# A graph layer with its preparation shared between VectorE and ScalarE, and no barrier ahead of the loop

**Profiler page.** One profiled execution on the slowest core, in us unless ns is written; L12 is line 12 of the kernel. 1 busy time (PEld: TensorE's weight loads), 2 busy tenths in 40 slices (PEclk: granted clock), 3 DMA queues, 4 the chain that ended last, 5 costly groups with the idle time before them and its releaser, 6 DMA issues. The chain is left out here.

```text
span 846.0 us, 31757 instructions
## 1 busy us (share of the span) xinstructions
PE 740.0 (87%) x9961; PEld 554.5 (66%) x9962; DVE 788.3 (93%) x1346; ACT 700.9 (83%) x1669; POOL 477.4 (56%) x472
## 2 busy tenths in 40 slices
PE   1467869999999999999999999999999999999984
PEld 0345647776777767776777677677767777767763
DVE  8999969999999999999999999999999999999863
ACT  0037748999999999999999999999999999999765
POOL 7966675575567557556656655754754755640000
PEclk9878989999999999999999999999999999999998
DMA  2234588888898888878889878888898887987552
GB/s 62 73 115 120 129 196 169 191 192 174 191 208 182 199 194 181 196 178 194 191 170 201 193 174 192 184 195 184 179 198 184 191 189 173 205 185 137 95 115 53
DMA packets 290133, 142.27 MB, mean 168 GB/s; under 512 B 267808, under 2 KB 267936, under 8 KB 290084
## 3 DMA queue, kind: packets, MB, share of 16 engines
q1 hardware_dynamic: 222820, 103.15, 54.5%
q0 software_dynamic: 16464, 25.72, 14.3%
q10 hardware_dynamic: 50800, 12.80, 6.7%
HBM read 114.67 MB, written 26.89 MB: 167 GB/s over the span
## 5 line engine op out<-in xcount | busy, mean ns | idle before, releaser
L498 POOL DMA_INDIRECT XA<-in_x,idx x392 | 427.1, 1090 | 241.5 <-DMA idx<-in_src 128.4
L890 PE MATMUL pT<-RM,MM 128*64 128x192 f32 x1568 | 201.6, 335 | 5.1 <-DVE Z L791 4.9
L890 PE MATMUL pT<-RF,MU 128*64 128x192 f32 x1568 | 196.6, 328 | 0.0
L890 PEld LDWEIGHTS pT<-RM,MM 128*64 128x64 f32 x1568 | 106.0, 138 | 86.6 <-issue 75.9
L926 PE MATMUL pY<-WN,shared 128*64 128x64 f32 x3136 | 112.9, 225 | 42.6 <-ACT shared L1013 42.6
L926 PEld LDWEIGHTS pY<-WN,shared 128*64 128x64 f32 x3136 | 99.4, 138 | 56.4 <-ACT shared L1013 56.4
L934 PE MATMUL pQ<-XT,QW 128*128 128x512 f32 x196 | 113.3, 661 | 15.8 <-DVE MM L774 15.7
L774 DVE TENSOR_TENSOR_SCAN MM<-EM,MM,pQ 128x512 f32<-128x512 bf16 x98 | 124.8, 1274 | 1.2 <-ACT SQ L960 1.1
L890 PEld LDWEIGHTS pT<-RF,MU 128*64 128x64 f32 x1568 | 115.2, 138 | 14.2
L779 DVE TENSOR_TENSOR_SCAN SS<-EM,SS,SQ 128x512 f32<-128x512 bf16 x98 | 123.7, 1262 | 0.0
L1035 ACT ACTIVATE shared<-shared,rsd 128x64 f32<-128x64 f32 x392 | 104.3, 338 | 21.7 <-issue 16.9
(11 more groups left out here) (212 smaller groups left out, 997.9 us busy)
## 6 DMA issues: line engine op xcount, KB each, us to landing
EM<-mask_scratch SPq DMA_DIRECT2D x98, 512.0 KB
win_all<-row_scratch SPq DMA_DIRECT2D x784, 29.8 KB
row_scratch<-R SPq DMA_DIRECT2D x98, 136.0 KB, 6.4
XT<-in_edge_attr POOLq DMA_DIRECT2D x49, 256.0 KB, 3.9
shared_x<-in_x SPq DMA_DIRECT2D x48, 256.0 KB
out<-shared ACTq DMA_DIRECT2D x48, 256.0 KB
XA<-in_x,idx POOLq DMA_INDIRECT x392
idx<-in_src SPq DMA_DIRECT2D x25, 8.0 KB, 2.2
```

The source lines that it names most:

```text
L498: pool.indirect_dma_start(out=XA[t.slot][:, k, :], out_offset=None, in_=x[:, :], in_offset=bass.IndirectOffsetOnAxis(ap=idx[:, t.slot, k:k ...
L890: mm(T[at:at + HALF, k, 0:3 * F], of[t.slot][:, k * P + at:k * P + at + HALF], w[:, :, :].rearrange("p a b -> p (a b)"), start=(k % (K // ...
```

**Starting point.**

| what | value |
|---|---|
| time, median of 3 | 848.75 us (848.24 to 851.39) |
| profiled execution | 847.66 us, its span 846.0 us |
| busy share of the span | DVE 93%, PE 87%, ACT 83%, POOL 56% |
| DVE busy in 160 to 400 us | 234.53 of 240.00 us |
| DVE busy in 20 to 40 us | 18.22 of 20.00 us |
| ACT busy in 20 to 40 us | 0.00 of 20.00 us |
| DVE busy in 100 to 120 us | 12.38 of 20.00 us |
| first scan of DVE (group 0, step 2) starts at | 51.41 us |

**Reference program.**

```
# x, edge_attr: (50000, 64); src, dst: 50000 edges, sorted by dst; the weights W_*, b_* are small
e = edge_attr @ W_e + b_e
m = concat([x[dst], x[src], e]) @ W_pre + b_pre
deg = segment_sum(1, dst);  degc = max(deg, 1)
mean, var = segment mean and variance of m by dst
std = sqrt(relu(var) + EPS)
mx, mn = segment_max(m, dst), segment_min(m, dst)    # 0 where a node has no edge
aggr = concat([mean, std, mx, mn])
avg_log = mean(log(deg + 1));  log_deg = log(degc + 1)
out = concat([x, aggr, aggr * (log_deg / avg_log), aggr * (avg_log / log_deg)])
out = (out @ W_post + b_post) @ W_lin + b_lin
return layernorm(x + out)
```

**Patch.** ScalarE takes over the copies of weights into doubled form, out of PSUM and with a changed sign, the 16 planes of `oh_b` that DVE made (each in two passes, Square of the distance and Relu of one minus it; four planes ahead of the loop and four in each of steps 0, 1 and 2), the two products `esc` and the three copies `esc_t`. DVE keeps the 25 planes of `oh_a`, now in step 0. POOL's 16 planes stay as they are. The three bf16 parts of the bias lie on partitions 0, 32 and 64 of a zeroed tile, and the matmul that adds them reads 65 partitions. `prep_done` is gone: each wait is for its own data. The histogram moves from step 2 to step 3. The diff, cut:

```diff
-HIST = 2
+HIST = 3
+ACT_DIGITS = (4, 4, 4, 4)
...
-        ones_b = sb("ones_b", [3, G], bf16)
+        ones_b = sb("ones_b", [2 * 32 + 1, HALF], bf16)
...
-        bias3 = sb("bias3", [3, 3, F], bf16)
+        split_in = sb("split_in", [1, 3, F])
+        split_hi = sb("split_hi", [1, 3, F], bf16)
...
+                each(V.memset(bias3[:, :, :], 0.0))
+                each(V.memset(LF[:, :], 0.0))
+                each(V.memset(LFq[F:P, :], 0.0))
...
-                each(V.tensor_copy(W11[:, 0:F], WPRE[:, 0, :]))
-                each(V.tensor_copy(W11[:, F:P], WPRE[:, 0, :]))
-                each(V.tensor_copy(W33[:, 0:F], WPRE[:, 2, :]))
-                each(V.tensor_copy(W33[:, F:P], WPRE[:, 2, :]))
-                link(V.tensor_copy(bpost_b[:, :], bpost_c[:, :].broadcast_to([F, P])))
-                mark(weights_doubled)
+                dve.wait_ge(s_d, seen[0])
...
-                dve.wait_ge(weights_turned, 1)
-                each(V.tensor_copy(WPT[0], pT[0:F, 0, 0:3 * P].rearrange("p (a b) -> p a b", a=3)))
-                each(V.tensor_copy(WPT[1], pT[0:F, 1, 0:3 * P].rearrange("p (a b) -> p a b", a=3)))
-                each(V.tensor_copy(WP0T[:, :], pN[0:F, 0, 0:F]))
-                for h in range(2):
-                    each(V.tensor_copy(WET[:, h * F:h * F + F], pN[0:F, 0, F:2 * F]))
-                    link(V.tensor_copy(LM[:, h * F:h * F + F], pN[:, 0, 2 * F:3 * F]))
-                link(V.memset(LF[:, :], 0.0))
-                link(V.tensor_copy(LF[0:F, :], LM[0:F, :]))
-                mark(turned_copied)
...
+                dve.wait_ge(folded_copied, 1)
+                V.tensor_tensor(WN1[0:F, :], pN[0:F, 0, 0:F], ident_c[:, :], ALU.add).then_inc(folded_copied, 1)
...
-                dve.wait_ge(weights_folded, 1)
-                for u in range(3):
-                    each(V.tensor_copy(RF[:, u, :], pT[:, 0, 2 * u * F:(2 * u + 1) * F]))
-                    link(V.tensor_copy(RMp[:, u, :], pT[:, 0, (2 * u + 1) * F:(2 * u + 2) * F]))
-                each(V.tensor_copy(RM[0:F, :, :], RMp[0:F, :, :]))
-                each(V.tensor_scalar(RM[F:P, :, :], RMp[F:P, :, :], -1.0, None, ALU.mult))
-                each(V.tensor_tensor(WN1[0:F, :], pN[0:F, 0, 0:F], ident_c[:, :], ALU.add))
-                each(V.tensor_copy(QW[0:F, 0:F], WPRE[:, 1, :]))
-                each(V.tensor_scalar(QW[0:F, F:P], WPRE[:, 1, :], -1.0, None, ALU.mult))
-                each(V.tensor_copy(QW[F:P, 0:F], pN[F:P, 0, F:2 * F]))
-                each(V.tensor_scalar(QW[F:P, F:P], pN[F:P, 0, F:2 * F], -1.0, None, ALU.mult))
-                link(V.tensor_tensor(q_bias[:, :], pN[:, 0, 2 * F:2 * F + 1], bpre_c[:, :], ALU.add))
-                each(V.memset(LFq[F:P, :], 0.0))
-                each(V.tensor_copy(LMq[:, :], q_bias[:, :].broadcast_to([P, 3])))
-                link(V.tensor_copy(LFq[0:F, :], q_bias[0:F, :].broadcast_to([F, 3])))
-                mark(folded_copied)
+                link(V.reciprocal(tmp[:, :], log_deg[:, :]))
+                mark(scalars_inverse)
                 dve.wait_ge(avg_done, 1)
-                link(V.tensor_scalar(avg[:, 0:1], pX[:, 0:1], 1.0 / N, None, ALU.mult))
+                link(V.tensor_scalar(avg[:, 0:1], pY[:, 0:1], 1.0 / N, None, ALU.mult))
                 link(V.reciprocal(avg[:, 1:2], avg[:, 0:1]))
-                link(V.tensor_scalar(avg[:, 2:3], avg[:, 1:2], LN2, None, ALU.mult))
+                mark(avg_ready)
+                each(V.tensor_scalar(avg[:, 2:3], avg[:, 1:2], LN2, None, ALU.mult))
                 link(V.tensor_scalar(avg[:, 3:4], avg[:, 0:1], 1.0 / LN2, None, ALU.mult))
-                link(V.reciprocal(tmp[:, :], log_deg[:, :]))
-                dve.wait_ge(node_weights_folded, 1)
-                each(V.tensor_copy(WN1[F:P, :], pT[F:P, 0, 0:F]))
-                each(V.tensor_copy(WN2[0:F, :], pT[0:F, 0, F:2 * F]))
-                each(V.tensor_copy(WN2[F:P, :], pT[F:P, 0, 2 * F:3 * F]))
-                each(V.tensor_scalar(v0[:, :], pN[:, 0, F:2 * F], avg[:, 2:3], None, ALU.mult))
-                link(V.tensor_scalar(bv[:, :], pN[:, 0, 2 * F:3 * F], avg[:, 3:4], None, ALU.mult))
-                link(V.tensor_tensor(v0[:, :], v0[:, :], bv[:, :], ALU.add))
-                link(V.tensor_tensor(v0[:, :], v0[:, :], pN[:, 0, 0:F], ALU.add))
-                link(V.tensor_copy(split_in[:, 0:3, :], pT[0:3, 1, 0:3 * F].rearrange("p (a f) -> p a f", a=3)))
-                link(V.tensor_tensor(split_in[:, 0, :], split_in[:, 0, :], v0[0:3, :], ALU.subtract))
+                dve.wait_ge(node_copied, 1)
+                each(V.tensor_copy(split_in[:, 1:3, :], pT[0:1, 1, F:3 * F].rearrange("p (a f) -> p a f", a=2)))
+                link(V.scalar_tensor_tensor(v0[:, :], pN[:, 0, F:2 * F], avg[:, 2:3], bv[:, :], ALU.mult, ALU.add))
+                link(V.scalar_tensor_tensor(v0[:, :], pN[:, 0, 2 * F:3 * F], avg[:, 3:4], v0[:, :], ALU.mult, ALU.add))
+                each(V.tensor_tensor(split_in[:, 0, :], pT[0:1, 1, 0:F], v0[0:1, :], ALU.subtract))
                 link(V.tensor_tensor(yb[:, :], pN[:, 0, 3 * F:4 * F], v0[:, :], ALU.add))
-                link(V.tensor_copy(bias_row[:, 0:F], yb[0:1, :]))
+                each(V.tensor_copy(bias_row[:, 0:F], yb[0:1, :]))
+                link(V.tensor_copy(split_hi[:, :, :], split_in[:, :, :]))
                 mark(bias_made)
 
-                link(V.tensor_copy(split_hi[:, :, :], split_in[:, :, :]))
+                each(V.tensor_copy(bias3[0:1, :, :], split_in[:, :, :]))
                 link(V.tensor_tensor(split_r1[:, :, :], split_in[:, :, :], split_hi[:, :, :], ALU.subtract))
+                each(V.tensor_copy(bias3[32:33, :, :], split_r1[:, :, :]))
                 link(V.tensor_copy(split_mid[:, :, :], split_r1[:, :, :]))
                 link(V.tensor_tensor(split_r2[:, :, :], split_r1[:, :, :], split_mid[:, :, :], ALU.subtract))
-                link(V.tensor_scalar(split_acc[:, :, :], split_hi[:, :, :], ident[0:3, 0:1], None, ALU.mult))
-                link(V.scalar_tensor_tensor(split_in[:, :, :], split_mid[:, :, :], ident[0:3, 1:2], split_acc[:, :, :], ALU.mult, ALU.add))
-                link(V.tensor_copy(split_lo[:, :, :], split_r2[:, :, :]))
-                link(V.scalar_tensor_tensor(bias3[:, :, :], split_lo[:, :, :], ident[0:3, 2:3], split_in[:, :, :], ALU.mult, ALU.add))
+                link(V.tensor_copy(bias3[64:65, :, :], split_r2[:, :, :]))
                 mark(biases_split)
-                mark(prep_done)
 
                 def windows(i):
...
-                        each(V.tensor_scalar(esc[:, 0, :], log_deg[:, :], avg[0:NG, 1:2], None, ALU.mult))
-                        link(V.tensor_scalar(esc[:, 1, :], tmp[:, :], avg[0:NG, 0:1], None, ALU.mult))
-                        mark(scalars_made)
-                    if n == 2:
-                        dve.wait_ge(scalars_turned, 1)
-                        for c in range(3):
-                            from_ = (pT[:, 0, :], pT[:, 1, :], pN[:, 0, :])[c]
-                            each(V.tensor_copy(esc_t[:, :, :, c + 1], from_[:, 0:K * NG].rearrange("p (k g) -> p g k", k=K)))
-                        dve.wait_ge(s_d, seen[0])
-                        mark(scalars_copied)
-                    if n == 1:
-                        for b in range(TB // 2, TB):
-                            each(V.tensor_scalar(oh_b[:, :, b, :], tb_b[:, :].rearrange("p (i c) -> p i c", c=TC), float(b), None, ALU.is_equal))
                         for a in range(TA):
                             each(V.tensor_scalar(oh_a[:, a, :], ta_b[:, :], float(a), None, ALU.is_equal))
                         dve.wait_ge(s_d, seen[0])
                         mark(digits_made)
+                    if n == LAG_TT - 1:
+                        dve.wait_ge(scalars_copied, 1)
...
                 mm(pN[:, 0, 2 * F:2 * F + 1], W33, be_c[:, :], start=True, stop=True).then_inc(weights_folded, 1)
-                pe.wait_ge(logs_summed, 1)
-                mm(pX[:, 0:1], ones[0:NG, :], log_sum[0:NG, :], start=True, stop=True).then_inc(avg_done, 1)
-                pe.wait_ge(folded_copied, 1)
+                pe.wait_ge(folded_copied, 2)
...
-                pe.wait_ge(prep_done, 1)
+                pe.wait_ge(logs_summed, 1)
+                mm(pY[:, 0:1], ones[0:NG, :], log_sum[0:NG, :], start=True, stop=True).then_inc(avg_done, 1)
 
                 def windows(i):
 
                     if i.number == HIST:
 
                         pe.wait_ge(digits_made, 2)
+                        pe.wait_ge(digit_near, TB // 2)
                         for c in range(L // TC):
                             last = mm(pL[:, 0:TA * TC], oh_b[:, c, :, :].rearrange("p b c -> p (b c)"), oh_a[:, :, TC * c:TC * c + TC],
                                       start=(c == 0), stop=(c == L // TC - 1))
                         last.then_inc(hist_done, 1)
                     if i.number == 1:
                         pe.wait_ge(scalars_made, 1)
```

(111 more changed lines are left out.)

**Outcome.** Change in run time: -0.4%.

The changed kernel takes 846.21 us (median of 20 runs, 842.75 to 851.21) where the kernel before takes 850.12 (median of 20, 848.24 to 854.94). The ratio is 0.996, with a 95% interval of 0.9946 to 0.9974, so it is faster by 3.9 us. The profiled execution took 844.55 us; its span is 842.9 us (846.0 before).

A forecast was written before the change was run, and what follows sets the result against it. VectorE sets the steady pace (234.53 of 240 us busy), but its 9 us start-up lead was to be absorbed at the wait for POOL's gather 11: 848.75 + 0, with +1 us for POOL and VectorE slowing each other, 849.8 us, range 846 to 854.

The forecast's parts named there:

- The first scan: VectorE's start-up: first scan expected at about 42 us instead of 51.4, 9 us earlier.
- the work taken off: VectorE's preparation: about 17 us leaves VectorE, 16 planes (3.49 us) among it; part returns as waits for ScalarE.
- a wait that VectorE doesn't set: Before step 11: POOL's planes end at 42.46 us, SyncE's index load waits for gather 11, VectorE sits 6.66 us.
- VectorE then reaches the same wait earlier and stands there some 15 us instead of 6.66: At the wait behind gather 11, until 112.36 us: VectorE arrives with its 9 us lead and idles it away.
- The gain is absorbed: 848.75 + 0: Whole kernel: none of the 9 us lead passes the wait behind gather 11, so the time changes by 0.
- The rival that let VectorE's whole lead through: Windows aren't held by the wait for POOL's gathers; VectorE's lead passes through, about 841 us; chance of faster 0.17.
- POOL and VectorE slow each other: VectorE's 25 planes (4.66 us) fall inside POOL's planes: at most 4.7 us late, up to 1 back; taken as +1 us.

**Why the prediction was wrong.**

**The main cause.** The kernel got faster by 3.9 us (850.12 to 846.21) because VectorE's loop starts 11.3 us earlier (first scan at 40.09 instead of 51.41 us), and by no more than that because nearly all of the lead is lost in the first steps: 2.7 us to ScalarE, which was busy with the planes and copies it had taken over when the second scan needed it, and most of the rest where POOL's gathers come late behind its 16 planes. Two measurements show it. With ScalarE kept busy for longer, so that the first scan of the changed kernel came at 49.06 us, the time was 850.37 us: the gain hangs on the early start. With POOL's 16 planes moved to VectorE, so that POOL gathers from 22 us on without planes in between, instead of gathering again at 43.8, the changed kernel took 833.49 us and the kernel before 847.54, 14.1 us apart. Most of the lead then lasts: it is 10.9 us at the first scan and 7.7 at step 10, where only 1.4 was left with POOL's planes in place.

**The first scan: right; the work taken off: right in sum.** The forecast was 17 us off VectorE and a first scan near 42 us; it came at 40.09. Ahead of it VectorE was busy for 35.11 us instead of 46.15, 11.0 less; 3.7 us went into its stretched compares, and another 2.4 us of the work taken away had stood behind the first scan.

**Right: a wait that VectorE doesn't set.** The forecast said that POOL's planes end near 42 us whatever VectorE does, and that SyncE's index load for group 12 waits for gather 11 with the windows behind it. In the changed kernel the planes ended at 43.53, the load went out at 102.49 us (103.31 before) and VectorE resumed at 109.97 (112.36). With the index load placed behind the windows in SyncE's order, the wait of 5.64 us was gone and the time 841.88 us.

**Wrong: the step "VectorE then reaches the same wait earlier and stands there some 15 us instead of 6.66".** The forecast expected VectorE to keep its lead of 9 us as far as step 11 and to lose it there. It stood 5.64 us, less than before. Nearly all of the lead had gone by then: it was 11.3 us at the first scan, 8.6 at step 3, 7.5 at step 4, 2.7 at step 5 and 1.4 at step 10, since the scan of step 3 waited 4.61 us for ScalarE and then TensorE waited 6.50 us for gather 3 and 3.48 us for gather 4 themselves (the second perhaps in part because of DMA traffic: gather 4 was in place 4.4 us after POOL's last issue for it, gather 3 1.4 us after). Behind SyncE's wait the lead was larger, 2.4 us. With the index load moved in both kernels the distance between them was 4.4 us, so that wait cost both kernels about the same and isn't where the gain was lost.

**Wrong: the step "The gain is absorbed: 848.75 + 0".** The forecast took the wait for gather 11 to be a clock that VectorE can't move. It ended 2.4 us earlier, and step 12 began 3.0 us earlier (117.85 instead of 120.85), in spite of POOL's later end; from there on both traced executions need 725 us. The term that was mis-sized is what passes of the lead: 0 in the forecast, 3.9 us measured, and this turned a forecast of +1.1 us into the wrong sign. That 846.21 still lies at the lower edge of the forecast's 846 to 854 is no merit of the mechanism; the range was counted from 848.75, and the kernel before measured 850.12 over 20 runs. The rival that let VectorE's whole lead through erred from the other end, and named 841 us.

**Right in kind, mis-sized: POOL and VectorE slow each other, "+1 us".** VectorE's 25 planes fell inside POOL's 16 as forecast and took 8.35 us instead of 4.66. POOL's took 21.38 instead of 19.96, 1.4 us longer, where the forecast's bound was 4.7. But with the first scan held back and the 25 planes still inside they took 20.12, so VectorE's planes cost POOL little; the rest came with VectorE's early scans. The Trainium skill, "SBUF — State Buffer", section "Who interferes with whom", says that a VectorE instruction in a mode that uses both ports and a GpSimd instruction lock each other out for its whole length. The trace agrees that the two slow each other, but shows no block of a whole POOL instruction: 25 compares of VectorE ended in 8.35 us in which each of POOL's took 1.26 us, so about four of VectorE's ended within each of POOL's.

**Open: by which way the 3.9 us pass.** In the changed kernel the last gathers were issued faster (the index load came 0.8 us earlier though POOL began gather 3 1.1 us later), and the windows landed sooner after their issue (5.19 us to VectorE's restart, 6.56 before, 6.20 with the first scan held back). Whether VectorE's idle time does this was tried, by filling its waits with compares (busy 26.44 instead of 14.70 us of the 30 from 40 us on). The median was 847.02 us, 0.8 more than without. But the traced execution took 850.2 us, with POOL's issues as slow as in the kernel before and VectorE 4.3 us later at step 10, so it doesn't settle the question. Whether the earlier loads of masks or the gathers that stall beside VectorE's planes carry the rest wasn't tried.

**What to carry to other kernels.**

Before work is moved off the busiest engine of a start-up phase, list every wait of the first steps that another engine's chain sets, here POOL's planes, then its gathers, then SyncE's order, and take the earliest, not only the longest. Moving 16 planes off the engine that feeds the pipeline gained 12.7 us on top of the change (846.21 to 833.49), but only 2.3 us without it (849.80 to 847.54), where the gathers wait for the loop's late start all the same. Placing one index load a step later in an in-order queue gained 4.3 us. Don't count a lead that meets such a wait as wholly lost: 3.9 of 11.3 us came through.

**What the hardware showed that I had not expected.**

Issuing an indirect DMA on POOL takes 0.94 us. Beside VectorE's run of bf16 compares one issue took 9.30 us in the kernel before with all 32 planes on VectorE, one 5.55 us in the kernel before with the index load moved, and one 5.05 us in the changed kernel with POOL's planes on VectorE. The first two ended 0.12 and 0.13 us after VectorE's last compare (51.04 against 50.92, and 50.88 against 50.75), the third 0.85 us after (38.57 against 37.72). It doesn't always happen: in the traced execution of the kernel before, four parts of a gather were issued beside the same compares in 0.94 to 1.05 us each.

The Trainium skill, "SBUF — State Buffer", section "SBUF: two separate sides", says that GpSimd can't write the descriptors of its DMAs while VectorE holds the ports they share, and the section "A bandwidth-pool intuition that's wrong (but worth ruling out)" puts the end of such a block about 115 ns behind VectorE's instruction. By the first two rows the trace agrees, with blocks that span many short instructions; the third row and the four issues that weren't held up don't follow it.

VectorE pays beside POOL too: its 25 compares took 8.35 us beside POOL's compares, and 4.36 us with POOL's taken away.
